# Making half of the u*B products on TensorE and splitting the products by C between whole steps

## The chip, the cores and the metric

The kernel runs on all 8 cores of one Trainium2 chip. Every core runs the same program on its own inputs, with no exchange between them: core 4b + q takes image b and computes one quarter q of its output rows. The metric is the device time of the slowest core in microseconds, as a median of several executions. A core has five engines that run their own instruction lists and meet at semaphores: TensorE (PE, with its weight loads as PEld), VectorE (DVE), ScalarE (ACT), GpSimd (POOL) and SyncE (SP), which here only starts transfers.

## The reference, cut to what matters

The input is x (2, 256, 64, 64), seen as 4096 tokens of 256 channels for each image. The tokens are put in another order by a permutation matrix, normalised over their channels, and run through two selective-scan (Mamba) blocks, one forwards (m1) and one on the reversed sequence (m2), with 512 inner channels and 16 states. The outputs are put back in order and mixed by a final product.

```python
xc = conv_b + sum(xp[:, k:k+ls, :] * conv_w[:, k] for k in range(4))
x = silu(xc);  x_dbl = x @ x_proj;  dt, B, C = split(x_dbl, [16, 32])
delta = softplus(dt @ dt_w + dt_b);  A = -exp(A_log)
def step(h, inp):                       # for each token
    dA = exp(delta_t[:, :, None] * A)
    h = h * dA + (delta_t * x_t)[:, :, None] * B_t[:, None, :]
    return h, einsum('bds,bs->bd', h, C_t)
y = (ys + x * D) * silu(z) @ out_proj
```

What matters here is the inner part. With u = delta * x, each of the 512 channels and 16 states has its own recurrence over the tokens, h[t] = dA[t] * h[t-1] + u[t] * B[state, t], and the output is the sum over the states of h[t] * C[state, t].

## The kernel before, in words

**Units and steps.** A core runs both directions over all 4096 tokens: 16 units (`UNITS`), 8 of each direction, of 512 tokens (T). A unit has 16 steps, g = 16 n + s. A step takes a half of the channels (two blocks of 128, `half`) and a pair of the 16 states: four blocks (b = 0 to 3) of 128 channels x 512 tokens. 256 steps make up the loop; they start at 125.2 us and end at 1867.4 us in the profile.

**One step.** ScalarE writes dA = exp(delta * A) of each block into one of four PSUM banks, `da_ps` (L1133). GpSimd writes u*B for all four blocks in one instruction, 128x2048, to one of five SBUF buffers, `hb[g % RING]` (L1270); B comes broadcast over the partitions by a transfer (`load_b`, ring of 2). VectorE scans each block (L1335): the state runs along the 512 tokens. A scan writes back over its bank or, for the blocks that GpSimd multiplies, into `hb`. VectorE then multiplies two or three of the blocks by C, from the bank into `hb` (L1341), GpSimd the other one or two in place in `hb`, three steps later (`C_LAG`, L1199); `pool_two` says in which steps it takes two. ScalarE saves the last column of each block as the start of the next unit (`save_low`, `save_high`). TensorE turns each block with four transposes that accumulate over the states in `y_ps` (L810, `sum_block`, three steps later, `LAG`), 16 instructions a step; that is how the states are summed. At steps 3 and 11 of a unit it first adds the products x * D (`skips`, L824).

**The rest of the unit.** Beside its steps a unit makes ready the next one: `STEPS` lists TensorE's products, which go through the two banks of `g_ps` in a fixed order and are each taken out by ScalarE (`take`). x0 to x3 are the input projection (L776, 4 instructions each), c0 to c3 the convolution as four diagonal matrices (L786, 8 instructions of 512 columns each), one in each of steps 2 to 5; then silu over 128x2048 (step 5), proj (L792), d0 to d3 (L797) with a softplus of three passes. Other work is spread over the units: the search of the permutation matrices ("f" products, L728, and the checks of ScalarE, L977), the gathers of rows by GpSimd, and the outputs z, y, o of the first direction. `MAKE` and `GRAB` say after which block of a step TensorE makes and ScalarE takes products. Every engine's order is written out by hand; a later instruction never overtakes an earlier one of its own engine.

**What a step waits for.** The bank of a block is free for the next step's exponential when VectorE has read it and ScalarE has saved its last column. The buffer `hb[g % RING]` is free when TensorE has turned it (`summed`). The two loads of B and C run ahead by the rings' sizes.

## Time and profile before

| | us |
|---|---|
| median of 3 runs (lowest, highest) | 1908.65 (1905.81, 1909.76) |
| the profiled execution's own time | 1905.59 |
| its span on the slowest core (7) | 1903.8 |
| spans of the eight cores | 1895.6 to 1903.8 |

| engine of core 7 | busy us | share of the span |
|---|---|---|
| VectorE | 1703.1 | 89% |
| GpSimd | 1733.7 | 91% |
| ScalarE | 1452.0 | 76% |
| TensorE | 1390.6 | 73% |

A busy time is the time in which at least one instruction of the engine runs; neighbours overlap a little, so a mean duration times a count can be more than it. The page also gives the clock that was granted to TensorE, as a share of 2.4 GHz: mean 0.794 on core 7, 0.834 on core 1.

### The profile page before, as it was taken

To read this page: it belongs to the slowest core of one execution; us is meant where nothing else is said; L and a number is where in the kernel's file an instruction comes from. 1 tells how busy PE (TensorE), PEld (TensorE's weight loads), DVE (VectorE), ACT (ScalarE), POOL (GpSimd) and SP (SyncE) were. 2 spreads that over 40 slices of the span, in tenths; PEclk is the share of its full clock that TensorE was granted. 3 is DMA by queue.
4 is the path that set the end of the run, shared out by engine and by line. 5 is a ranking of instruction groups with operands and counts; after the bars stand their busy time and mean duration, and the time that the engine had idled before them with its cause. 6 is when DMAs were issued, how large, how long until landed. Compare 5 with 4: busy or idle time off the path is not lost.

```text
span 1903.8 us, 25032 instructions; the slowest of 8 cores (1895.6 to 1903.8 us)
## 1 busy us (share of the span) xinstructions
PE 1390.6 (73%) x7554; PEld 970.1 (51%) x7554; DVE 1703.1 (89%) x1891; ACT 1452.0 (76%) x3194; POOL 1733.7 (91%) x671
## 2 busy tenths in 40 slices
PE   1667786878868685775879776787879787776565
PEld 1224555555655564444556554555556555545444
DVE  0049999999999999989999999999999999999994
ACT  3367788777877878787887888788887888787763
POOL 0059999999999999999999999999999999999994
PEclk9868896866769697786768888877778777888798
DMA  8858888788888878878878879888888878887542
GB/s 257 288 159 267 248 265 262 224 274 267 245 255 249 268 241 255 252 237 254 250 259 241 258 245 279 255 245 255 251 252 253 258 245 258 264 252 217 179 166 83
DMA packets 149888, 463.22 MB, mean 243 GB/s; under 512 B 19920, under 2 KB 41680, under 8 KB 149744
## 3 DMA queue, kind: packets, MB, share of 16 engines
q1 hardware_dynamic: 141072, 444.59, 75.9%
q0 software_dynamic: 5120, 10.52, 1.9%
q10 hardware_dynamic: 3552, 6.42, 1.0%
q8 instruction: 62, 1.02, 0.2%
q14 instruction: 82, 0.67, 0.1%
HBM read 434.20 MB, written 27.26 MB: 242 GB/s over the span
## 4 chain that ended last, share of the span: by engine, by line
DVE 25%; issue 21%; PE 19%; POOL 13%; ACT 11%; DMA 8%; SPq 1%; DVEq 0%; ACTq 0%; POOLq 0%
DVE da_ps L1335 13%; POOL arena L1270 8%; PE g_ps L786 8%; DVE arena L1341 8%; DMA arena<-bc_scr 6%; PE y_ps L810 4%; POOL arena L1199 3%; ACT da_ps L1133 3%; DVE arena L1335 3%; PE g_ps L776 3%; DVE arena L1314 2%; PE g_ps L797 1%; PE y_ps L824 1%; DMA arena<-spiral_dram 1%; SPq L588 1%
## 5 line engine op out<-in xcount | busy, mean ns | idle before, releaser
L1270 POOL TENSOR_TENSOR arena<-arena 128x2048 f32<-128x2048 f32 x256 | 1159.4, 4529 | 13.4 <-PE y_ps L810 5.4
L1335 DVE TENSOR_TENSOR_SCAN da_ps<-da_ps,arena 128x512 f32<-128x512 f32 x708 | 879.2, 1273 | 59.9 <-ACT da_ps L1133 52.9
L1133 ACT ACTIVATE da_ps<-arena 128x512 f32<-128x512 f32 x1024 | 684.3, 684 | 17.5 <-ACT arena L915 0.5
L810 PEld LDWEIGHTS y_ps<-arena 128*128 128x128 f32 x4096 | 581.4, 167 | 137.0 <-issue 75.5
L810 PE MATMUL y_ps<-arena 128*128 128x128 f32 x4096 | 619.9, 319 | 31.4 <-POOL arena L1199 29.0
L1341 DVE TENSOR_TENSOR arena<-da_ps,arena 128x512 f32<-128x512 f32 x708 | 454.1, 671 | 1.3 <-DMA arena<-bc_scr 1.3
L1199 POOL TENSOR_TENSOR arena<-arena 128x512 f32<-128x512 f32 (+1 forms) x256 | 391.2, 1528 | 10.6 <-ACT arena L1000 6.1
L1335 DVE TENSOR_TENSOR_SCAN arena<-da_ps,arena 128x512 f32<-128x512 f32 x316 | 393.2, 1260 | 0.0
L786 PE MATMUL g_ps<-arena 128*128 128x512 f32 x512 | 256.6, 649 | 6.2 <-ACT arena L925 4.8
L1000 ACT ACTIVATE arena<-da_ps 128x2 f32<-128x2 f32 (+1 forms) x452 | 75.4, 167 | 195.3 <-DVE arena L1341 191.4
L977 ACT ACTIVATE arena<-arena 128x1024 f32<-128x1024 f32 x192 | 200.6, 1045 | 0.2 <-issue 0.2
L797 PE MATMUL g_ps<-arena 16*128 16x512 f32 x128 | 103.6, 944 | 87.8 <-ACT arena L942 79.7
L786 PEld LDWEIGHTS g_ps<-arena 128*128 128x128 f32 x512 | 100.2, 206 | 115.0 <-issue 105.6
L776 PE MATMUL g_ps<-arena 128*128 128x512 f32 x256 | 136.7, 685 | 25.8 <-ACT arena L925 21.5
L728 PE MATMUL g_ps<-arena 128*128 128x2 bf16 x1536 | 48.7, 164 | 132.3 <-issue 99.0
L1240 POOL DMA_INDIRECT arena<-x_tok_dram,rows x32 | 31.6, 987 | 104.1 <-ACT arena L906 100.5
L728 PEld LDWEIGHTS g_ps<-arena 128*128 128x128 bf16 x1536 | 46.7, 101 | 145.1 <-issue 125.5
L824 PE MATMUL y_ps<-arena 128*128 128x128 f32 x512 | 84.4, 329 | 48.2 <-ACT arena L1021 47.9
L824 PEld LDWEIGHTS y_ps<-arena 128*128 128x128 f32 x512 | 78.7, 238 | 58.6 <-issue 54.4
L1007 ACT ACTIVATE arena<-arena 128x1 f32<-128x1 f32 (+1 forms) x256 | 49.2, 192 | 72.8 <-DVE arena L1335 72.7
L776 PEld LDWEIGHTS g_ps<-arena 128*128 128x128 f32 x256 | 54.3, 224 | 88.2 <-issue 60.6
L792 PE MATMUL g_ps<-arena 128*48 128x512 f32 x128 | 82.0, 801 | 22.1 <-issue 22.1
(97 smaller groups left out, 1051.5 us busy)
## 6 DMA issues: line engine op xcount, KB each, us to landing
arena<-bc_scr SPq DMA_DIRECT2D x512, 512.0 KB, 6.6
arena<-spiral_dram SPq DMA_DIRECT2D x216, 512.0 KB, 9.2
arena<-despiral_dram SPq DMA_DIRECT2D x64, 512.0 KB, 7.4
y_scr<-arena SPq DMA_DIRECT2D x32, 512.0 KB, 9.6
xt_scr<-arena ACTq DMA_DIRECT2D x8, 512.0 KB, 8.6
xn_scr<-arena SPq DMA_DIRECT2D x32, 128.0 KB, 9.8
arena<-xt_scr SPq DMA_DIRECT2D x8, 512.0 KB, 9.2
arena<-in_proj_dram SPq DMA_DIRECT2D x2, 512.0 KB, 16.0
```

Of the source, the lines that this page charges most:

```text
L728: m = nc.tensor.matmul(bank[:, 0:2], high, lay.places_bf[:, b], start=(b == 0), stop=(b == NT - 1))
L776: m = nc.tensor.matmul(bank, lay.w_in[:, k, col:col + P], moving, start=(k == 0), stop=(k == KD - 1))
L786: m = nc.tensor.matmul(bank, lay.conv_diag[:, j, a], x_pre[:, j, a:a + T], start=(a == 0), stop=(a == TAPS - 1))
L797: m = nc.tensor.matmul(bank, lay.w_dt[W:W + DTR, j * P:(j + 1) * P], proj[W:W + DTR], start=True, stop=True)
L810: m = nc.tensor.matmul(sums_at(q, b % KH), hb[g % RING][:, b, q * P:(q + 1) * P], ident, is_transpose=True, start=False, stop=last, skip_g ...
L824: m = nc.tensor.matmul(sums_at(q, k), xs[n % 2][:, at, q * P:(q + 1) * P], lay.skip_diag[n // NCH][:, at], start=(k == 0 and q % 2 == 0), ...
L977: nc.scalar.activation(piece, piece, ACT.Exp, scale=-3e38, accum_out=lay.zeros[:, p.cell:p.cell + 1]).then_inc(counted, 1)
L1133: nc.scalar.activation(da_ps[:, b], delta(n, k), ACT.Exp, scale=a_neg[n // NCH][:, k, st:st + 1]).then_inc(da_ready, 1)
L1199: nc.gpsimd.tensor_tensor(h, h, c_bc[g % C_RING][:, T:].unsqueeze(1).to_broadcast([P, BLOCKS - first, T]), ALU.mult).then_inc(hc_pool, 1)
L1270: nc.gpsimd.tensor_tensor(hb[g % RING].rearrange("p (s k) t -> p s k t", s=2), both, rows_b, ALU.mult).then_inc(bu_ready, 1)
L1335: nc.vector.tensor_tensor_scan(h, da_ps[:, b], hb[g % RING][:, b], where[:, st, k:k + 1], ALU.mult, ALU.add).then_inc(scanned, 1)
L1341: nc.vector.tensor_tensor(hb[g % RING][:, b], da_ps[:, b], c_bc[g % C_RING][:, b // 2 * T:(b // 2 + 1) * T], ALU.mult).then_inc(hc_vector, 1)
```

## The change

In half of the steps, those with s % 8 in (2, 3, 6, 7) (`TENSOR_PAIRS`, `by_tensor`), u*B is made by TensorE. The other half are "bank steps".

- Such a TensorE step: GpSimd multiplies a small identity by two rows of B, giving diagonals of 64 tokens and two states interleaved (`scale`, 128x512 for the step, ring of 2). TensorE multiplies turned blocks of u by them (`fill`, 16 matmuls with 64 rows, 128 columns), into the four banks of `da_ps`, where the two states of a channel block lie interleaved over two banks. The exponentials go to SBUF, into `hb`; the scan reads both and writes `hb`. GpSimd multiplies all four blocks by C in one instruction (128x2048).
- A bank step: as before, but VectorE multiplies all four blocks by C, and GpSimd none.
- u is turned by TensorE (`t0` to `t3`, four transposes each) and taken out by ScalarE; B is also made with tokens on the partitions (`bt`, 16 matmuls a unit). u shrinks to one half of the channels, the second half being made in step 6, the first of the next unit in step 14.
- The products of a unit move to the bank steps: c0 and c1 in step 4, c2 and c3 in step 5, silu in step 6, d products in 9 and 13. ScalarE's order is written anew. Blocks are numbered by channel block first, then state. The ring of eye pieces is 7 in place of 8, and the tiles 4 to 7 are turned inside the first two steps.

The core of the diff:

```diff
+TENSOR_PAIRS = (2, 3, 6, 7)
+def by_tensor(g):
+    return g % PAIRS in TENSOR_PAIRS
-EYE_RING = 8
+EYE_RING = 7
-STEPS = {0: [("x0", 1), ("x1", 1)], 1: [("x2", 1), ("x3", 1)], 2: [("c0", 1)], 3: [("c1", 1)], 4: [("c2", 1)], 5: [("c3", 1)],
-         7: [("proj", 1)], 8: [("d0", 1), ("d1", 1)], 13: [("d2", 1), ("d3", 1)]}
+STEPS = {0: [("t0", 0), ("t1", 0), ("x0", 1), ("x1", 1)], 1: [("x2", 1), ("x3", 1)], 4: [("c0", 1), ("c1", 1)],
+         5: [("c2", 1), ("c3", 1)], 8: [("t2", 0), ("t3", 0), ("proj", 1), ("bt", 1)], 9: [("d0", 1), ("d1", 1)],
+         13: [("d2", 1), ("d3", 1)]}
+SOFT_AT = {10: 0, 14: 2}
 def vector_blocks(g):
-    n, s = divmod(g, STEPS_PER_UNIT)
-    return BLOCKS - 2 if s in pool_two(n) else BLOCKS - 1
+    return 0 if by_tensor(g) else BLOCKS
...
+        def fill(g, k, part):
+            n, s = divmod(g, STEPS_PER_UNIT)
+            at = kind_index(g)
+            if part == 0:
+                pe.wait_ge(scaled, at + 1)
+                pe.wait_ge(taken, took("t" + str(s // PAIRS * KH + k), n))
+                wait_block_free(pe, g - 1, 2 * k + 1)
+                if not by_tensor(g - 1):
+                    pe.wait_ge(saved, saves(g - 1) if k else saves(g - 2) + 1)
+            else:
+                pe.wait_ge(filled, FILLS * at + 2 * k + 1)
+            for q in range(2):
+                for h in range(2):
+                    bank = (h + part) % 2
+                    rows_of, tile, first = slice(HT * h, HT * (h + 1)), 2 * bank + q, (q * 2 + h) * 2 * HT
+                    m = nc.tensor.matmul(da_ps[:, 2 * k + bank, first:first + 2 * HT], lay.u_turned[rows_of, tile, k],
+                                         lay.b_diag[at % SCALE_RING][rows_of, tile], start=True, stop=True)
+            m.then_inc(filled, 1)
...
+                if mine:
+                    fill(g, 1, 0)
+                else:
+                    make_some(todo, 2)
+                if s % PAIRS == LAG:
+                    fill(g, 1, 1)
+                    skips(n, s // PAIRS)
+                sum_late(g, 0)
+                if mine and s % PAIRS != LAG:
+                    fill(g, 1, 1)
+                sum_late(g, 1)
+                if mine:
+                    make_some(todo, 2)
+                if following:
+                    fill(g + 1, 0, 0)
+                else:
+                    make_some(todo, len(todo))
+                sum_late(g, 2)
+                if following:
+                    fill(g + 1, 0, 1)
+                sum_late(g, 3)
...
+        def tensor_step(n, s, g, left):
+            if g >= RING:
+                act.wait_ge(summed, g - RING + 1)
+            for b in range(BLOCKS):
+                exponential(g, b)
+            if by_tensor(g - 1):
+                count_one(g)
+                ...
+                save_all(g - 1)
+            else:
+                save_low(g - 1)
+                take_all(left)
+                if s in SOFT_AT and n + 1 < UNITS:
+                    for f in (1, 2):
+                        for j in range(SOFT_AT[s], SOFT_AT[s] + 2):
+                            softplus(f, j, n + 1)
+                count_one(g)
+                if s == SILU_AT:
+                    silu(n)
+                save_high(g - 1)
...
+        def scale(g):
+            n, s = divmod(g, STEPS_PER_UNIT)
+            at, first = kind_index(g), 2 * TC * (s % PAIRS)
+            ...
+            rows_b = lay.b_tok[n % 2][:, first:first + 2 * TC].rearrange("p (s q) -> p q s", s=2).unsqueeze(2)
+            nc.gpsimd.tensor_tensor(lay.b_diag[at % SCALE_RING].rearrange("p q (t s) -> p q t s", s=2),
+                                    lay.ident_half.unsqueeze(1).unsqueeze(3).to_broadcast([P, TC, HT, 2]),
+                                    rows_b.to_broadcast([P, TC, HT, 2]), ALU.mult).then_inc(scaled, 1)
...
         def scan(g, b):
+            if by_tensor(g):
+                if b % 2 == 0:
+                    dve.wait_ge(filled, FILLS * kind_index(g) + b + 2)
+                a, bu = hb[g % RING][:, b], product_block(g, b)
+                h = a
```

## Rows read from the trace of the kernel before

**Rows 1.** The cores: time from first to last instruction, mean granted TensorE clock.
```profile
core 7: 1903.8 us, clock 0.794
```

**Rows 2.** The page, busy time, share of the span and instructions of each engine.
```profile
PE 1390.6 (73%) x7554; PEld 970.1 (51%) x7554; DVE 1703.1 (89%) x1891; ACT 1452.0 (76%) x3194; POOL 1733.7 (91%) x671
```

**Rows 3.** Busy time by stretch (start:end, length, engines, PEclk, DMA share, GB/s): the loop.
```profile
125.20:1867.40 1742.20, 1317.34 (x7114) 927.92 (x7112) 1684.71 (x1841) 1387.66 (x3035) 1700.10 (x647) 0.79 0.80 247
```

**Rows 4.** Groups of instructions: busy us, mean ns of one, idle time before and its releaser.
```profile
L1270 POOL TENSOR_TENSOR arena<-arena 128x2048 f32<-128x2048 f32 x256 | 1159.4, 4529 | 13.4 <-PE y_ps L810 5.4 <-issue 5.2 <-DMA arena<-bc_scr 2.5
L1335 DVE TENSOR_TENSOR_SCAN da_ps<-da_ps,arena 128x512 f32<-128x512 f32 x708 | 879.2, 1273 | 59.9 <-ACT da_ps L1133 52.9 <-POOL arena L1270 6.7 <-issue 0.3
L1133 ACT ACTIVATE da_ps<-arena 128x512 f32<-128x512 f32 x1024 | 684.3, 684 | 17.5 <-ACT arena L915 0.5 <-ACT arena L942 0.4 <-ACT arena L1000 0.2
...
L1341 DVE TENSOR_TENSOR arena<-da_ps,arena 128x512 f32<-128x512 f32 x708 | 454.1, 671 | 1.3 <-DMA arena<-bc_scr 1.3
L1335 DVE TENSOR_TENSOR_SCAN arena<-da_ps,arena 128x512 f32<-128x512 f32 x316 | 393.2, 1260 | 0.0
...
L1199 POOL TENSOR_TENSOR arena<-arena 128x512 f32<-128x512 f32 x196 | 249.5, 1273 | 7.1 <-ACT arena L1000 6.1
...
L1199 POOL TENSOR_TENSOR arena<-arena 128x1024 f32<-128x1024 f32 x60 | 141.7, 2362 | 3.5 <-ACT arena L1007 1.9 <-DMA arena<-bc_scr 1.4
...
L824 PE MATMUL y_ps<-arena 128*128 128x128 f32 x512 | 84.4, 329 | 48.2 <-ACT arena L1021 47.9
```

**Rows 5.** Timeline of VectorE (start us, us, what, count): part of two steps.
```profile
1017.61 2.45 DVE L1335 TENSOR_TENSOR_SCAN arena<-da_ps,arena 128x512 f32<-128x512 f32 x2
1019.98 2.44 DVE L1335 TENSOR_TENSOR_SCAN da_ps<-da_ps,arena 128x512 f32<-128x512 f32 x2
1022.33 1.27 DVE L1341 TENSOR_TENSOR arena<-da_ps,arena 128x512 f32<-128x512 f32 x2
1023.51 1.28 DVE L1335 TENSOR_TENSOR_SCAN da_ps<-da_ps,arena 128x512 f32<-128x512 f32 x1
```

**Rows 6.** Busy time by stretch: steps 0 to 5 of a unit; a part of another.
```profile
1001.60:1045.20 43.60, 42.59 (x178) 27.26 (x177) 43.60 (x47) 34.81 (x73) 42.94 (x16) 0.81 0.80 238
...
249.00:262.00 13.00, 13.00 (x98) 9.02 (x97) 13.00 (x15) 10.65 (x26) 12.71 (x6) 1.00 0.69 233
```

**Rows 7.** Timeline of TensorE in the two stretches of rows 6.
```profile
1022.05 4.38 PE L786 MATMUL g_ps<-arena 128*128 128x512 f32 x8
1026.26 2.31 PE L824 MATMUL y_ps<-arena 128*128 128x128 f32 x16
1028.39 2.28 PE L810 MATMUL y_ps<-arena 128*128 128x128 f32 x16
...
252.78 3.60 PE L786 MATMUL g_ps<-arena 128*128 128x512 f32 x8
256.22 0.94 PE L728 MATMUL g_ps<-arena 128*128 128x2 bf16 x32
257.02 2.03 PE L824 MATMUL y_ps<-arena 128*128 128x128 f32 x16
258.89 1.91 PE L810 MATMUL y_ps<-arena 128*128 128x128 f32 x16
260.64 1.88 PE L786 MATMUL g_ps<-arena 128*128 128x512 f32 x4
```

**Rows 8.** Timeline of TensorE's weight loads ahead of the loop, products of 512 columns.
```profile
89.46 0.20 PEld L792 LDWEIGHTS g_ps<-arena 128*48 128x48 f32 x1 [0.65 <-issue]
...
100.23 0.33 PEld L797 LDWEIGHTS g_ps<-arena 16*128 16x128 f32 x1 [0.52 <-issue]
```

**Rows 9.** Timeline of ScalarE around the silu of a unit.
```profile
1042.60 1.28 ACT L1026 ACT_TABLE_LOAD   x1
...
1047.64 0.17 ACT L1000 ACTIVATE arena<-da_ps 128x2 f32<-128x2 f32 x1
```

More of the change, by code:

```diff
@@ L550, in saves @@
     def saves(g):
[L552 removed]
+        return sum(1 if by_tensor(o) else 2 if vector_blocks(o) == BLOCKS else 3 for o in range(g + 1))
     def delta_half(n, half):
@@ L826, in skips, with make_some, sum_late @@
             m.then_inc(skipped, 1)
+        def make_some(todo, count):
+            for _ in range(min(count, len(todo))):
+                make(*todo.pop(0))
+        def sum_late(g, b):
+            if g >= LAG:
+                sum_block(g - LAG, b)
         for p in plan.first:
@@ L1110, in scalar_program, with take_all, count_one, normalise_one @@
             after("proj", 0)
+            take("bt", 0)
             softplus_pair(0, 0)
             softplus_pair(0, 2)
+        def take_all(products):
+            for p in products:
+                take(*p)
+                after(*p)
+        def count_one(g):
+            if not again and g in COUNT_AT:
+                count(COUNT_AT[g])
+        def normalise_one(g):
+            if not again:
+                for i in range(EARLY_TILES, NT):
+                    if FIND_AT[i] + NORM_LATER == g:
+                        normalise(i)
@@ new lines, in tensor_step @@
+        def tensor_step(n, s, g, left):
[5 more added lines that the diff above has]
+                count_one(g)
+                if s in SUMS_AT:
+                    back, half = SUMS_AT[s]
+                    if n + back >= 0:
+                        for i in range(2):
+                            take_sums(n + back, half, i)
+                save_all(g - 1)
+            else:
+                save_low(g - 1)
[8 more added lines that the diff above has]
+                save_high(g - 1)
+            normalise_one(g)
+            take_all(plan.step(n, s))
@@ new lines, in first_bank_step, with second_bank_step @@
+        def first_bank_step(n, s, g):
+            for b in range(BLOCKS):
+                if g:
+                    if b == 2:
+                        save_all(g - 1)
+                    wait_block_free(act, g - 1, b)
+                exponential(g, b)
+            normalise_one(g)
+            take_all(plan.step(n, s))
+            count_one(g)
+        def second_bank_step(n, s, g):
+            for b in range(BLOCKS):
+                if b == 0:
+                    save_low(g - 1)
+                    act.wait_ge(saved, saves(g - 2) + 1)
+                if b == 2:
+                    save_high(g - 1)
+                    act.wait_ge(saved, saves(g - 1))
+                wait_block_free(act, g - 1, b)
+                exponential(g, b)
+            normalise_one(g)
+            count_one(g)
+            return plan.step(n, s)
@@ L1114, in scalar_program, with silu @@
+        def silu(n):
+            if n + 1 < UNITS:
+                silu_x(n + 1)
+            if not again and n >= NCH:
+                silu_z(n - NCH)
+            if n + 1 < UNITS or not again:
+                nc.scalar.preload_act_table_set("natural_log_exp_and_others")
+            if n == LAST0 - 1:
+                act.wait_ge(made, took("c3", LAST0))
+                taps_on_diagonals(1)
         for n in range(UNITS):
-            front = n + 1 < UNITS
+            left = []
             for s in range(STEPS_PER_UNIT):
-                todo = plan.step(n, s)
```

344 lines of the change are left out of this document (181 added, 163 removed).

## Prediction

> **What bounds the kernel now.** I read the views in this order. First the cores: the slowest is core 7, with a mean granted TensorE clock of 0.794 [rows 1]. Then the busy shares of the page: DVE 89%, POOL 91%, ACT 76%, PE 73% [rows 2]. These are means over a start and a tail too, so I took the stretch of the 256 steps alone, from the first scan at 125.2 us to the end of the last product by C at 1867.4 us [rows 3]: 1742.2 us, with DVE 1684.7, POOL 1700.1, ACT 1387.7 and PE 1317.3 busy. Before it lie 125.2 us and behind it 1903.8 - 1867.4 = 36.4 us. VectorE and GpSimd are both full (97 and 98%), and TensorE looks as if it had 425 us to spare. The groups of instructions [rows 4] show what fills the two: 1024 scans and 708 products by C on VectorE, 256 products u*B of 4529 ns and 256 products by C on GpSimd. The timeline of VectorE [rows 5] gives the prices with the overlap of neighbours taken out: two scans 1019.98 - 1017.61 = 2.37 us, two products 23.51 - 22.33 = 1.18 us, so 1.185 and 0.59 us each.
>
> The view that decides is the last: stretches chosen by what TensorE does. From 1001.6 to 1045.2 us (steps 0 to 5 of a unit, where the next unit's input and convolution products are made) PE is busy 42.6 of 43.6 us at a granted clock of 0.81, and from 249 to 262 us 13.0 of 13.0 us at 1.00 [rows 6]. TensorE's 425 us of slack lie in steps 6 to 15; in steps 0 to 5 it is as full as VectorE.
>
> **VectorE and GpSimd, what goes.** After the change VectorE multiplies 4 blocks by C in 128 steps and none in the other 128: 512 products in place of 708. 196 x 0.59 = 116 us go, and VectorE's own work in the loop falls from 1684.7 to 1569 us. A step without TensorE products (a "bank step", B) is 4 x 1.185 + 4 x 0.59 = 7.1 us of it, one with them (T) 4.73. GpSimd does 128 u*B and 128 products by C of the same 128x2048 size, 256 x 4.53 = 1160 us as now, and instead of the 249.5 + 141.7 us of its present products by C [rows 4] 128 scaled diagonals of 128x512. Their nearest row is the 128x512 product, 1273 ns; 1.27 to 2.4 us each (the 128x1024 row is the upper bound, for the finer access), so 163 to 307 us, and I take 163. GpSimd loses 84 to 228 us and stops being a bound. A scan that reads every second word of PSUM has no row; the two forms there are differ by 13 ns, I take no difference, and 0.1 us either way would be 51 us. Exponentials that go to SBUF: no difference (684 ns each [rows 4]; 0.03 us either way on 512 is 15 us, beside VectorE anyway). 128 of the 512 broadcast loads of B and C go; of the stretches shown the fullest has a DMA share of 0.80, and VectorE waited 1.3 us for them in the whole run [rows 4], so nothing is gained or lost. The ring of eye pieces is one shorter: 0 to 10 us lost, taken as 0, since its readers lag by steps.
>
> **TensorE, what comes.** A T step adds 16 matmuls, each of 64 rows by 128 columns in f32. An f32 matmul of 128 columns stands in the trace as two instructions (the skip products, L824, 16 instructions for 8 matmuls), so 32 instructions. Their price: 16 of them take 1028.39 - 1026.26 = 2.13 us at granted 0.81 and 258.89 - 257.02 = 1.87 us at 1.00 [rows 7], 0.133 and 0.117 us each. That few rows make it no cheaper is in [rows 8]: 512 columns with a 16-row operand (L797) come every 0.52 + 0.33 = 0.85 us, with 128 rows (L792), 11 us earlier, every 0.65 + 0.20 = 0.85 us. So one behind the other a T step's 32 are 3.7 us at 1.00. The code alternates the upper and lower 64 rows; if the second half's matmuls run beside the first's, a group of 8 instructions takes 5 slots, and it is 2.3 us. No row shows that. I take the middle, 3.0 us, and keep both ends: 128 x 3.0 = 384 us (294 to 474).
>
> The Trainium skill, "TensorE: Matmul & The Clock Gate", Part 3 on packing small matmuls, says that matmuls on different row groups run concurrently; with it the sum would be the 294 us. Against this stands "TensorEngine Tiling (Array Packing)", Key Properties: "Changing tiling mode (not just tile) drains the TensorE", and here each group of four such matmuls lies between transposes of all 128 rows, eight changes in a T step; no row shows their price. At 0.2 us a drain (worked out below from the skip products) they would be 1.6 us a T step, 205 us, in place of the 128 us that I take for waits.
>
> The transposes of u are 4 x 4 a unit, 256 x 0.109 = 28 us (0.109 is (260.64 - 258.89) / 16, [rows 7]); the turned B (512 instructions of 16 columns) lies between 0.03 (the 32 bf16 instructions of the search, 257.02 - 256.22 = 0.8 us [rows 7]) and 0.109 us each, 15 to 56 us; I take 35. TensorE's present 1317.3 us at a mean clock of 0.79 are about 1041 us at 1.00. Sum at 1.00: 1041 + 384 + 28 + 35 = 1488 us (1378 to 1599).
>
> At what clock? Stretches in which PE is full were granted 0.81 or 1.00 [rows 6]; their middle, 0.905, makes it 1488 / 0.905 = 1644 us. That alone is over VectorE's 1569.
>
> **Where it bites.** Between the second half of T step 3 and the first of T step 6, VectorE has 4.73 + 2 x 7.1 = 18.9 us of work. TensorE has in its order: the fill of step 3's high pair (about 2.4 us with its waits), 16 skip instructions 1.9, 16 sum transposes 1.75, then c0 and c1 at 3.44 us each (256.22 - 252.78 [rows 7]) where the kernel before has one convolution product a step, 16 sums, c2 and c3, 8 sums 0.9, and the fill of step 6, 2.4: 24.9 us at 1.00, and with the same rows at 0.81 (4.21 us a product) about 30. VectorE stands 6 to 11 us there, in 15 units. ScalarE takes c0 and c1 ahead of step 5's exponentials, so the wait is passed on through it, step 5 first.
>
> **Waits that the change adds.** A fill waits for two scans or two products by C, then once for its own first part: in each of the four places of a T step the last matmul has to drain (mean of one 329 ns [rows 4] against 0.12 between starts, 0.2 us) and a semaphore to pass. Queued behind it on TensorE are the sum transposes and the next products. 0 us if the transposes between the two parts cover it all, 1.6 if no cover; I take 1.0 us a T step, 128 us. In step 6 `save_high`, on which step 6's high fill waits, stands behind the silu on ScalarE: table load, silu, and the table load back end 5.0 us later (1042.60 to 1047.64 [rows 9]). Its like is in VectorE's idle time now (52.9 us behind exponentials [rows 4]); 2.7 us x 15 = 40 us on TensorE. In steps 10 and 14 it stands behind two `d` products taken and four softplus passes, about 4 us against the 3.5 us that VectorE's high blocks cover; 0 to 3 us each, I take 0.7, 22 us. Together 190 us (60 to 340).
>
> **The sum.** Loop 1644 + 190 = 1834 us. Start: its f products come earlier and tiles 4 to 7 are turned inside the loop; the first u*B began at 116.3 us behind them; 0 to 12 us gained, I take 5. Span 120 + 1834 + 36 = 1990 us against 1903.8. The profiled execution itself was 1905.6 us, 1.8 over its span, and the median of the runs shown is 1908.65, 3.1 more. Predicted 1995 us.
>
> **Rivals.** (1) VectorE stays the bound and its saving arrives: the row halves overlap, PE is granted 1.00 throughout as in the full stretch of [rows 6], and its 1378 us fit beside VectorE's. Then the loop is 1569, plus the 57 us that VectorE idles now (1742.2 - 1684.7), plus what the crowded stretch lacks even so: 23.7 - 18.9 = 4.8 us (fills of 1.8 us) x 15 = 72: 1698 us, span 1698 + 156 = 1854 with the earlier start, 1860 as a median. For it: PE busy without a gap was at 1.00 in one stretch, against 0.79 over the loop with its idle time [rows 3, 6]. Against: it needs both, and the other waits at almost nothing. It decides from where TensorE's full stretch gets under some 20 us. (2) The halves don't overlap and each drain counts: 1599 / 0.905 = 1767, + 190 = 1957, + 156 = 2113, 2120 as a median. For it: no row has two matmuls side by side. By the Trainium skill's rule on packing this rival falls. (3) The gains and stalls cancel: VectorE's 116 us are used up by 7 us a unit of new stalls, 1905 us.
>
> A scaled diagonal of 2.4 us changes no case: GpSimd would have 1700.1 - 391.2 + 307 = 1616 us in the loop, which still fits beside 1698.
>
> **How the numbers follow.** The forecast, 0.48, with a range of its own of 1940 to 2060. Rival (1) 0.27, rival (2) 0.20, rival (3) 0.05. Changes over 0.2% (about 4 us) can be told from none here. Slower 0.68, same 0.04, faster 0.28. The range leaves out the worst of (2) and the best of (1): 1840 to 2130 us.
>
> **What would show it.** In the profile after: PE's share of the loop over 88%; VectorE's share under 90%, and the longest waits of its scans in steps 4 to 6 of a unit, for the fills or for exponentials behind c0 and c1; the idle time of TensorE small there. If the 16 matmuls of a T step take under 2.5 us in the timeline, the overlap is real; over 3.5 us, it isn't. Scans of 1.2 us and products by C of 0.6 us should be as now, GpSimd under 90%. Wrong is the forecast if VectorE is still over 95% busy in the loop, or if PE at 1.00 has idle time of its own in steps 4 and 5.

## The result and the profile after

| | before | after |
|---|---|---|
| median of 5 runs, us (lowest, highest) | 1908.54 (1904.52, 1909.76) | 2256.17 (2243.89, 2338.22) |
| the profiled execution's own time, us | 1905.59 | 2251.79 |
| its span on the slowest core, us | 1903.8 | 2249.9 |

The ratio after to before is 1.181 (95% interval 1.178 to 1.185): slower by 348 us. The forecast was 1995 us, slower by 86, with a range to 2130. So the direction was right, and the size was wrong by 261 us, outside the range. In some executions one die ran at a lower granted clock and some per cent longer (here the one of 2338.22 us); the ratio, and every time that is given below, leaves these out.

The cores and the page of the kernel after, as [rows 1, 2]; the last two lines are the page's chain of work that ended last.

```profile
core 5: 2249.9 us, clock 0.840
...
PE 1849.6 (82%) x12418; PEld 1298.1 (58%) x12418; DVE 1609.1 (72%) x1695; ACT 1412.4 (63%) x2950; POOL 1506.3 (67%) x543
...
PE 49%; ACT 27%; issue 10%; DVE 6%; POOL 4%; DMA 3%; SPq 1%; ACTq 0%; POOLq 0%; DVEq 0%
```

No engine is full any more. VectorE lost 94 us of work and fell from 89 to 72% of the span. The loop of 256 steps, as [rows 3]:

```profile
107.80:2208.50 2100.70, 1770.14 (x11935) 1248.82 (x11936) 1590.43 (x1645) 1349.97 (x2796) 1475.10 (x520) 0.84 0.58 173
```

VectorE stands 2100.7 - 1590.4 = 510 us in the loop, where before it stood 57.5. That is the whole result: -94 us of work, +453 us of waits, -12 us for start and tail together (107.8 + 41.4 in place of 125.2 + 36.4). The chain of work that ended last lies for 49% of the span on TensorE, 27% on ScalarE and 6% on VectorE: it goes through the engines that VectorE waits for. Who it waits for is in the groups of instructions, as [rows 4]:

```profile
L1540 DVE TENSOR_TENSOR_SCAN da_ps<-da_ps,arena 128x512 f32<-128x512 f32 x512 | 630.1, 1276 | 305.7 <-ACT da_ps L1158 235.0 <-POOL arena L1466 67.7 <-ACT arena L1133 3.0
L1540 DVE TENSOR_TENSOR_SCAN arena<-arena,da_ps 128x512 f32<-128x512 f32 x512 | 621.9, 1265 | 203.4 <-PE da_ps L911 196.1 <-ACT arena L1158 6.1 <-ACT arena L1133 0.2
...
L1466 POOL TENSOR_TENSOR arena<-arena 128x2048 f32<-128x2048 f32 x128 | 580.7, 4536 | 584.4 <-PE y_ps L887 560.0 <-DMA arena<-bc_scr 24.3
L1401 POOL TENSOR_TENSOR arena<-arena 128x512 f32<-128x512 f32 x128 | 158.0, 1235 | 0.0
...
L911 PE MATMUL da_ps<-arena 64*128 64x128 f32 x4096 | 453.2, 350 | 227.8 <-ACT arena L1133 220.7 <-DVE arena L1540 3.6
```

The first two rows are the scans of bank steps and of TensorE steps (B and T steps below). In B steps they wait for exponentials (235 us) and for GpSimd's u*B (68), in T steps for the fill (196). Each producer waits in its turn: the fill 221 us for ScalarE's saved columns (L1133), u*B 560 us for a state buffer that TensorE has turned (L887). The waits form a ring through four engines. Not all of this idle time reaches a scan: of the 221 us, 3.7 us a unit lie before the third group of step 6, where VectorE waits too, but 3.4 and 4.4 before the first groups of steps 2 and 14, where the first scan waits 0.9 and 0.8; and of GpSimd's 560 the scans see some 70 to 80.

Two places hold over a third of it. I took VectorE's idle time ahead of each scan, by step and block of a unit, and by which of the scan's inputs was made last (this rule puts 229 us on exponentials, 80 on u*B and 198 on fills, near the releasers in the rows above). The largest of the means over 16 units are 6.8 us before the first scan of step 9 (5.9 of it for the exponential), 4.9 us before the third scan of step 6 (the fill), 3.1 in step 5, 2.8 in step 1; the others are at most 2.4. The first two are 187 of the 507 us. The timeline of the kernel after (start us, us, what, count, idle before and its releaser) shows the place in step 6 first, then step 9:

```profile
1485.01 1.28 ACT L1169 ACT_TABLE_LOAD   x1
...
1488.75 1.28 ACT L1329 ACT_TABLE_LOAD   x1
1490.05 0.17 ACT L1133 ACTIVATE arena<-da_ps 128x2 f32<-128x2 f32 x1
...
1490.36 1.23 PE L911 MATMUL da_ps<-arena 64*128 64x128 f32 x8 [3.90 <-ACT arena L1133]
...
1493.91 2.45 DVE L1540 TENSOR_TENSOR_SCAN arena<-arena,da_ps 128x512 f32<-128x512 f32 x2 [5.43 <-PE da_ps L911]
...
1497.73 4.54 POOL L1466 TENSOR_TENSOR arena<-arena 128x2048 f32<-128x2048 f32 x1 [12.35 <-PE y_ps L887]
...
1505.41 5.33 PE L869 MATMUL g_ps<-arena 128*48 128x512 f32 x8 [1.93 <-ACT arena L1068]
1510.67 3.75 PE L863 MATMUL g_ps<-arena 128*128 128x16 f32 x32
...
1514.45 0.29 ACT L1072 ACTIVATE arena<-g_ps 128x64 f32<-128x64 f32 x1 [3.02 <-PE g_ps L863]
...
1516.59 2.47 DVE L1540 TENSOR_TENSOR_SCAN da_ps<-da_ps,arena 128x512 f32<-128x512 f32 x2 [6.41 <-ACT da_ps L1158]
```

Step 6: the silu between its two table loads holds back the save of the high columns (L1133) until 1490.05; the fill stands 3.9 us for it, the scan 5.4, and GpSimd's next u*B 12.4, as the transposes that free its buffer stand behind the fill. Step 9: proj (L869, 5.33 us, most of it at the lower clock) and the turned B (L863, 3.75 us) run one after the other; ScalarE takes both (L1072) before it makes step 9's exponentials, and the scan stands 6.4 us.

### The profile page after: what moved, and what is told of

Read it like the earlier page. It is cut to its first block, busy times and chain, and to the rows that moved or that the text cites. A ratio compares the mean times of both kernels' runs of the same rounds, so it can differ in the third digit from the quotient of the medians.

```text
span 2249.9 us, 33788 instructions; the slowest of 8 cores (2226.8 to 2249.9 us)
## 1 busy us (share of the span) xinstructions
PE 1849.6 (82%) x12418; PEld 1298.1 (58%) x12418; DVE 1609.1 (72%) x1695; ACT 1412.4 (63%) x2950; POOL 1506.3 (67%) x543
## 4 chain that ended last, share of the span: by engine, by line
PE 49%; ACT 27%; issue 10%; DVE 6%; POOL 4%; DMA 3%; SPq 1%; ACTq 0%; POOLq 0%; DVEq 0%
PE da_ps L911 15%; PE y_ps L887 13%; ACT da_ps L1158 7%; PE g_ps L851 6%; ACT arena L1158 5%; ACT arena L1110 4%; PE g_ps L869 3%; PE g_ps L841 3%; PE g_ps L863 3%; PE y_ps L924 2%; DVE arena L1540 2%; DVE da_ps L1540 2%; POOL arena L1380 2%; POOL arena L1466 2%; PE g_ps L793 1%
## 5 line engine op out<-in xcount | busy, mean ns | idle before, releaser
L1540 DVE TENSOR_TENSOR_SCAN da_ps<-da_ps,arena 128x512 f32<-128x512 f32 x512 | 630.1, 1276 | 305.7 <-ACT da_ps L1158 235.0
L1540 DVE TENSOR_TENSOR_SCAN arena<-arena,da_ps 128x512 f32<-128x512 f32 x512 | 621.9, 1265 | 203.4 <-PE da_ps L911 196.1
L887 PE MATMUL y_ps<-arena 128*128 128x128 f32 x4096 | 681.5, 310 | 9.9 <-POOL arena L1380 9.9
L911 PE MATMUL da_ps<-arena 64*128 64x128 f32 x4096 | 453.2, 350 | 227.8 <-ACT arena L1133 220.7
L887 PEld LDWEIGHTS y_ps<-arena 128*128 128x128 f32 x4096 | 515.5, 157 | 150.4 <-issue 101.1
L911 PEld LDWEIGHTS da_ps<-arena 64*128 64x128 f32 x4096 | 341.5, 231 | 343.9 <-issue 334.7
L1158 ACT ACTIVATE da_ps<-arena 128x512 f32<-128x512 f32 x512 | 331.4, 679 | 23.6 <-DVE arena L1540 18.8
L1158 ACT ACTIVATE arena<-arena 128x512 f32<-128x512 f32 x512 | 326.7, 711 | 28.4 <-PE y_ps L887 25.7
L1547 DVE TENSOR_TENSOR arena<-da_ps,arena 128x512 f32<-128x512 f32 x512 | 324.7, 676 | 0.0
L1401 POOL TENSOR_TENSOR arena<-arena 128x512 f32<-128x512 f32 x128 | 158.0, 1235 | 0.0
L869 PE MATMUL g_ps<-arena 128*48 128x512 f32 x128 | 77.5, 762 | 38.3 <-ACT arena L1068 34.1
L1391 POOL TENSOR_TENSOR arena<-arena 128x1024 f32<-128x1024 f32 x32 | 75.8, 2370 | 23.1 <-DVE arena L1512 23.1
```

Of the source, the lines that this page charges most:

```text
L869: m = nc.tensor.matmul(bank[0:W + DTR], lay.w_proj[:, k], xs[n % 2][:, k], start=(k == 0), stop=(k == KI - 1))
L887: m = nc.tensor.matmul(sums_at(q, b // 2), hb[g % RING][:, b, q * P:(q + 1) * P], ident, is_transpose=True, start=False, stop=last, skip_g ...
L911: m = nc.tensor.matmul(da_ps[:, 2 * k + bank, first:first + 2 * HT], lay.u_turned[rows_of, tile, k], lay.b_diag[at % SCALE_RING][rows_of, ...
L1158: nc.scalar.activation(where[:, b], delta(n, k), ACT.Exp, scale=a_neg[n // NCH][:, k, st:st + 1]).then_inc(da_ready, 1)
L1401: nc.gpsimd.tensor_tensor(lay.b_diag[at % SCALE_RING].rearrange("p q (t s) -> p q t s", s=2), lay.ident_half.unsqueeze(1).unsqueeze(3).to_ ...
L1540: nc.vector.tensor_tensor_scan(h, a, bu, where[:, k, st:st + 1], ALU.mult, ALU.add).then_inc(scanned, 1)
```

## The experiments

"Exp", "u*B" and "fill" below are VectorE's idle time before scans in the loop in us, by the input made last (core of the trace). "Clock" is the mean granted clock of that core.

| kernel | us | PE busy, clock | exp | u*B | fill |
|---|---|---|---|---|---|
| after | 2256 | 1850, 0.84 | 229 | 80 | 198 |
| e1 one row half | 2544 | 2227, 0.69 | 345 | 19 | 433 |
| e2 one tap | 2202 | 1686, 0.83 | 181 | 105 | 170 |
| e3 save first | 2159 | 1807, 0.86 | 246 | 71 | 97 |
| e4 late takes | 2190 | 1819, 0.85 | 85 | 167 | 185 |
| e5 u*B first | 2252 | 1851, 0.84 | 244 | 28 | 232 |
| e6 = e3 + e4 | 2085 | 1770, 0.88 | 83 | 164 | 89 |
| e7 = e6 + e5 | 2110 | 1770, 0.88 | 90 | 78 | 196 |
| e8 full rows | 2163 | 1687, 0.85 | 174 | 105 | 137 |
| e9 = e6, one tap | 2072 | 1661, 0.84 | 96 | 163 | 74 |
| e10 halves in turn | 2260 | 1852, 0.84 | 216 | 92 | 202 |
| e11 = e6, 6 buffers, 5 pieces | 2125 | 1806, 0.87 | 166 | 28 | 191 |
| e13 = e6, 5 pieces | 2230 | 1788, 0.86 | 272 | 90 | 125 |
| e14 = e6, light TensorE | 2036 | 1558, 0.83 | 106 | 166 | 26 |
| e15 = e6, light GpSimd | 2029 | 1763, 0.89 | 90 | 47 | 154 |
| e16 = e6, both light | 1929 | 1501, 0.86 | 96 | 29 | 74 |

The kernel before took 1909 to 1923 us beside these. All but e12 and e17 rest on one time each, and the kernel before alone differs by 14 us between these groups of runs, so a difference under some 20 us can't be told from none here.

### What a fill costs: e1, e8, e10

**e1** leaves out the lower 64 rows of every product, so half of u*B is missing.

```diff
-                for h in range(2):
+                for h in range(1):
```


> The changed kernel with only the upper 64 rows' matmuls of each fill (h = 0): 16 instructions of a T step in place of 32, half of u*B left out. In the changed kernel a group of 8 takes 0.65 us at granted clock 1.00; 4 should take 0.43. Theory T (TensorE's amount of work sets the time): 0.22 x 4 x 128 = 113 us less work at 1.00, 130 us at 0.84, so 2256 falls to about 2125 us. Theory W (it is waits in the fixed orders of ScalarE and TensorE): a fill is answered 0.4 us sooner in the places where VectorE waits for it, 4 or 5 a unit, so 20 to 50 us less, 2205 to 2235 us.

It took 2544 us, 288 more than after. Both expectations missed, since both took fewer matmuls to be no worse. TensorE in e1 (its core, then its timeline at the lower clock level) and in after at the same level:

```profile
core 4: 2542.2 us, clock 0.692
...
1011.83 1.22 PE L911 MATMUL da_ps<-arena 64*128 64x128 f32 x4
1012.98 1.12 PE L887 MATMUL y_ps<-arena 128*128 128x128 f32 x4
```
```profile
1021.88 1.23 PE L911 MATMUL da_ps<-arena 64*128 64x128 f32 x8 [7.25 <-ACT arena L1133]
1023.04 1.11 PE L887 MATMUL y_ps<-arena 128*128 128x128 f32 x4
...
1000.35 0.72 PE L911 MATMUL da_ps<-arena 64*128 64x128 f32 x8
1001.00 0.66 PE L887 MATMUL y_ps<-arena 128*128 128x128 f32 x4
1001.59 0.71 PE L911 MATMUL da_ps<-arena 64*128 64x128 f32 x8
```

From start to start four instructions of one half take 12.98 - 11.83 = 1.15 us, eight of both halves 1.16. So the two row halves run side by side, and the second costs nothing. TensorE's work at full clock, taken as busy time times mean clock, is nearly the same in both kernels (2227 x 0.692 = 1541 us, 1850 x 0.84 = 1554); what differs is the granted clock, 0.69 for 0.84. That the clock made the 288 us is argued from this: VectorE, ScalarE and GpSimd have the same busy time as in after (within 6 us), and no run changes the clock alone. Why it was granted less, no run here tells. The Trainium skill, "TensorE: Matmul & The Clock Gate", Part 3, says that matmuls on different row groups run concurrently. The trace agrees, with four instructions in 1.15 us and eight in 1.16.

**e8** has the same count as e1, with all 128 rows in each (half of each product is left out, and the diagonal is wrong).

```diff
-                for h in range(2):
+                for h in range(1):
-                    rows_of, ... = slice(HT * h, HT * (h + 1)), ...
+                    rows_of, ... = slice(0, P), ...
```


> As the run with half of the fills (16 instructions a T step in place of 32, half of u*B left out), but each matmul has all 128 rows instead of 64. The half fills took 2544 us at a granted clock of 0.69, though they have fewer instructions; four of them took 1.15 us at the lower clock level, as much as eight of the alternating ones. If that is what matmuls of 64 rows on one half cost (weight load and product no longer overlap, and the clock falls), then here four take 0.85 us at the lower level and 0.43 at 1.00, the clock is back at 0.84 or more, and the time is 2080 to 2150 us. If it is the missing half of the data or the order of the four alone, the time stays above 2400 us.

It took 2163 us, just above what was expected. In its timeline no group pays for a change:

```profile
1014.55 0.61 PE L911 MATMUL da_ps<-arena 128*128 128x128 f32 x4
1015.00 0.60 PE L887 MATMUL y_ps<-arena 128*128 128x128 f32 x4
1015.43 0.61 PE L911 MATMUL da_ps<-arena 128*128 128x128 f32 x4
```

A group of four slots takes 0.45 us and the four transposes 0.43; in after (1000.35 on) the same four slots take 0.65 and the transposes 0.59. Going from full rows to halves and back costs 0.20 + 0.16 = 0.36 us, four times in a T step: 1.4 us at full clock, 184 us over the loop if it counted in full each time. It doesn't: TensorE's work at full clock falls by 115 us from after to e8 (1554 to 1687 x 0.853 = 1439), and the time by 93. In after's single records the instructions start in pairs, 3 to 7 ns apart, and the pairs every 0.11 us, as fast as full rows; as one half's instructions never start so in e1, a pair is one of each half. The extra lies at the changes, where two starts in a row are 0.16 to 0.22 us apart in place of 0.11. The Trainium skill, "TensorEngine Tiling (Array Packing)", Key Properties, says that a change of mode drains TensorE; the trace agrees that a change costs time, about 0.18 us.

**e10** orders the two halves one after the other (`for h` outside `for q`).

> The changed kernel with the loops over row halves and tiles exchanged: both matmuls of the upper half, then both of the lower, the same 32 instructions a T step. The half fills (4 instructions of one half) took 1.15 us at the lower clock level, as long as 8 alternating. If the row halves overlap only when they alternate, a group of 8 takes 4 of its 7 neighbours one behind the other: 0.65 us at 1.00 becomes 1.1 to 1.3, 230 to 330 us more of TensorE's time, and by both theories at least half of it is seen: 2370 to 2600 us, the clock as low as in the half fills (0.70). If the order within a group is indifferent, 2250 us.

It took 2260 us, no change; expected was far more. Its group of eight, to the start of the next transposes, takes 8.52 - 7.36 = 1.16 us as in after:

```profile
1007.36 1.23 PE L911 MATMUL da_ps<-arena 64*128 64x128 f32 x8 [0.45 <-ACT arena L1133]
1008.52 1.11 PE L887 MATMUL y_ps<-arena 128*128 128x128 f32 x4
```

In its single records the instructions start in pairs too, 14 to 41 ns apart. So the overlap isn't lost by a coarser alternation.

### The amount of TensorE's work, and the crowded steps: e2, e12

**e2** makes one conv tap of four (the convolution is wrong): `for a in range(TAPS - 1, TAPS)`.

> The changed kernel with one of the four taps of the convolution, three left out: each of c0 to c3 takes 0.86 us at 1.00 in place of 3.44. Theory T: 10.3 us a unit less at 1.00, 12.3 at 0.84, x 16 = 195 us less: about 2060 us. Theory W: only VectorE's stalls in steps 4 to 6 that hang on c0 to c3 go (1.3 + 3.1 + 1.2 us a unit by the trace): 85 us less, about 2170 us.

2202 us: TensorE has some 155 us less at full clock (1554 against 1686 x 0.83), and the time falls by 54. That is far from the 195 of theory T, but short of the 85 of W too: of the 5.6 us a unit that VectorE stands before the first scans of steps 4 to 6, 4.2 stayed. In step 5 the wait for the exponential, behind ScalarE's takes of c0 and c1, went from 1.5 us to none, and the one for u*B rose from 1.6 to 2.3. The crowded stretch is one wait in a row of them.

**e12** is the kernel before with c0 and c1 in step 4, c2 and c3 in step 5, as the change has them.

> The kernel before with its convolution products moved as in the change: c0 and c1 in step 4, c2 and c3 in step 5, nothing else. By my forecast's step on the crowded stretch TensorE's work in steps 4 and 5 is 2 x (6.9 + 1.75) = 17.3 us at 1.00 against 13.0 us of VectorE's, less in steps 2 and 3, so what is needed is only that VectorE's next exponentials wait behind the takes: 2 to 5 us a unit, 30 to 80 us more, 1940 to 1990 us. If TensorE's lag is taken up by the three steps between a scan and its turn, no change, 1910 us.

1937.3 us (1935.3 to 1944.2), ratio 1.015 (1.013 to 1.018): 28 us, just under the lower edge of 30. Its scans wait longer for exponentials than in [rows 4], 90.3 us for 52.9, nearly all of it before the first scan of step 6 (4.4 us a unit, 2.2 in the kernel before), not of step 5 as the forecast had it:

```profile
L1335 DVE TENSOR_TENSOR_SCAN da_ps<-da_ps,arena 128x512 f32<-128x512 f32 x708 | 880.7, 1276 | 96.6 <-ACT da_ps L1133 90.3 <-POOL arena L1270 5.9 <-issue 0.3
```

### The order of ScalarE and GpSimd: e3 to e7, e9

**e3** saves the high columns first in the T steps that follow a B step.

```diff
             else:
                 save_low(g - 1)
+                save_high(g - 1)
                 take_all(left)
...
-                save_high(g - 1)
```


> The changed kernel with one edit of ScalarE's order: in T steps after a bank step, save_high (on which the fill of the high pair waits) stands ahead of the softplus passes, the count and the silu. No work changes. Theory T: no change, 2250 us. Theory W: the 4.9 us a unit that VectorE stands before the third block of step 6 fall to about 1, and those of steps 10 and 14 (0.1 and 0.5) go: 60 to 80 us less, 2175 to 2195 us.

2159 us, 97 less; the stall in step 6 fell from 4.9 to 0.1 us a unit (77 us in all), and the scans' waits for fills from 196 to 96:

```profile
L1540 DVE TENSOR_TENSOR_SCAN arena<-arena,da_ps 128x512 f32<-128x512 f32 x512 | 618.9, 1264 | 119.5 <-PE da_ps L911 96.3 <-ACT arena L1158 22.2 <-ACT arena L1133 0.2
```

**e4** lets ScalarE take proj and the turned B after the first two scans' exponentials of step 9 (and the second product of steps 0 and 4 later too).

```diff
-            take_all(plan.step(n, s))
+            now = 1 if s in (0, 4) else 0 if s == 8 else len(todo)
+            take_all(todo[:now])
...
+            return todo[now:]
...
+                if b == 1:
+                    take_all(late)
```


> The changed kernel with another edit of ScalarE's order: in the first bank step of each pair it takes t products after its second exponential, and leaves the last products of the step (x1; c1; proj and bt) to the next step, where it takes them behind the first two exponentials. No work changes. Theory T: no change, 2250 us. Theory W: VectorE's stalls before steps 1, 5 and 9 (2.8, 3.1 and 6.8 us a unit) fall by half or more: 100 to 160 us less, 2090 to 2155 us.

2190 us, 66 less. The stall in step 9 fell from 6.8 to 3.7 us a unit and the waits for exponentials from 229 to 85, but those for u*B rose from 80 to 167: of the 144 us, 87 were handed to the next producer.

**e5** puts GpSimd's u*B before its product by C in the second B step of a pair.

```diff
-                if g >= C_LAG:
+                bank_pair = g > 0 and not by_tensor(g) and not by_tensor(g - 1)
+                if g >= C_LAG and not bank_pair:
                     times_c(g - C_LAG)
...
+                if g >= C_LAG and bank_pair:
+                    times_c(g - C_LAG)
```


> The changed kernel with one edit of GpSimd's order: in the second bank step of a pair it makes u*B (and the scaled diagonal) ahead of the product by C of three steps before. No work changes. Theory G (VectorE waits for a GpSimd chain u*B, diagonal, product by C, u*B of 14.8 us, begun only when TensorE frees a buffer): the 80 us of scan waits put down to u*B fall to about 20: 40 to 60 us less, about 2200 us. Theory T (TensorE's amount of work): no change, 2250 us. If the exponentials of steps 1, 5 and 9 come late anyway, they hide most of it: above 2230 us.

2252 us, no change: u*B waits fall by 52 us, the two others rise by 49.

**e6** is e3 and e4 together.

> The changed kernel with both edits of ScalarE's order (save_high first, and the late takes). Alone they gave 2159 and 2190 us against about 2252. If the waits are separate the gains add: 97 + 62 = 160 us, 2095 us. If they only hand the wait on (the late takes already moved it from exponentials to u*B), less than 120 us, 2135 us or more. Theory T, that TensorE's work is the bound, would leave it near 2150 us.

2085 us: 172 less than after, where the single edits gave 97 and 66. They are two separate causes, and their gains add. It is the fastest of the variants that leave nothing out, and still 166 us behind the kernel before on its chip (1919).

**e7** adds e5's order to e6.

> All three edits of order: save_high first, late takes, u*B first. With the exponentials out of the way the 166 us of scan waits for u*B in the run of the late takes should now go too: 1980 to 2020 us. If TensorE's work is the floor (its busy time in the loop at clock 1.00 is 1487 us, at 0.87 it is 1710), it ends at 2000 us or above with TensorE over 93% busy.

2110 us, missed: it is no faster than e6; u*B waits fall by 86 us and fills' rise by 107.

**e9** is e6 with one conv tap (wrong convolution).

> Both edits of ScalarE's order and one tap of the convolution in place of four (three left out). One tap alone gave 2202 against about 2252 us, the two edits 2085. Theory W (the waits are what is paid, TensorE's amount of work is not): again some 50 us less, 2030 to 2045. Theory T2 (TensorE's work comes to the fore once ScalarE's order is mended): the 12 us a unit of product time that go now count in full or nearly, 150 to 190 us less, 1895 to 1935.

2072 us, 13 less, and the kernel before took 10 us less beside it (1909 for 1919): no change that counts. PE's busy time fell by 108 us, less than the work that went, as its clock was granted at 0.84 in place of 0.88. TensorE's sum in the crowded steps is not what holds e6.

### Rings: e11, e13, e17

**e11** gives e6 a sixth state buffer, and takes the room from the permutation pieces.

```diff
-RING = 5
+RING = 6
-EYE_RING = 7
+EYE_RING = 5
```


> The two edits of ScalarE's order, and six h buffers in place of five, paid for with five eye pieces in place of seven. u*B then waits for the step six before to be turned, not five. Theory G (GpSimd stands at the buffers that TensorE frees late, 316 us before u*B in the run of both edits, and begins its chain late): the scan waits for u*B (164 us) fall under 60: 1960 to 2010 us. If five eye pieces are too few, waits for the search products eat it: above 2060 us.

2125 us, 40 over e6, where a gain of 75 or more was expected. Even the loss isn't firm: in its other execution cores 0 to 3 took 2046 to 2068 us, and those of e6 2068 to 2083. **e13** has the second edit alone.

> The kernel with the outputs saved first on ScalarE and the late takes (2084.55 us), with the ring of the transposed input tiles cut from 7 to 5 and everything else kept, the five state buffers too: the control of the run with six state buffers (2124.85 us), which had both edits. Theory S (the sixth buffer itself hurts, as it lets GpSimd run ahead of what the other engines can follow): 2075-2095 us, no change, with the scans waiting 150-175 us behind u*B as before. Rival E (the shorter ring of input tiles holds up TensorE or GpSimd's gathers, and that cost the 40 us): 2110-2140 us.

(What the text calls input tiles are the permutation pieces, and the outputs saved first are the high columns.) 2230 us: rival E in direction, with 145 us where it expected 25 to 55. So five pieces cost some 145 us and the sixth state buffer gave some 105 back (140 and 90 if each time is put against the kernel before beside it; one execution each). e11 alone would have led to the wrong verdict on the buffer. TensorE in e13 stands 205 us for the pieces' loads, in e6 34 (waits: total us, times, longest):

```profile
PE g_ps L793 <- DMA arena<-despiral_dram: 148.9, 44, 10.1
...
PE g_ps L793 <- DMA arena<-spiral_dram: 55.7, 29, 8.0
```

The pieces are loaded by SyncE (L655), in one queue with the rows of C (L734), which wait for GpSimd's product by C. In after that queue's waits begin with:

```profile
SPq L734 <- POOL arena L1380: 1620.7, 126, 22.8
```

**e17** is the kernel before with the change's own cut, 8 to 7 pieces.

> The kernel before with one edit of the change alone: seven slots for the permutation pieces instead of eight (EYE_RING). On the changed kernel's base 7 to 5 slots cost 145 us, through TensorE standing 205 us for these pieces' DMAs. Theory N (seven slots still cover the reload, as TensorE stands 50 to 53 us for them in both traces): 1905-1925 us, no change to +0.5%. Rival P (the eighth slot is worth half of what the two others were): 1960-1990 us, and TensorE stands over 90 us for these DMAs.

1939.7 us (1937.3 to 1949.4), ratio 1.011 (1.009 to 1.013): 21 us, between the two expectations, so both missed. TensorE stands 90 us for the pieces, as rival P expected; in the kernel before it is 33, not the 50 to 53 that the expectation gives. The forecast took 0 for this edit (0 to 10). First e17, then the kernel before:

```profile
PE g_ps L728 <- DMA arena<-despiral_dram: 52.4, 14, 6.0
PE g_ps L728 <- DMA arena<-spiral_dram: 37.9, 18, 7.6
```
```profile
PE g_ps L728 <- DMA arena<-spiral_dram: 32.2, 16, 8.8
```

### What holds e6: e14, e15, e16

**e14** is e6 with e8's fill and e2's tap, **e15** is e6 with GpSimd's product by C on 1024 of its 2048 columns, **e16** has both (the parts named are left out or wrong). The edit of e15, whose row of C is cut to match:

```diff
-... hb[g % RING].rearrange("p (k s) t -> p k (s t)", k=KH)
+... hb[g % RING].rearrange("p (k s) t -> p k (s t)", k=KH)[:, :1]
```


> The same base (2084.55 us) with TensorE made light in both places: 16 instead of 32 instructions for u*B in a T step, each on all 128 rows (half of each product is left out and half the diagonal is wrong), and one of four conv taps. TensorE's own work falls from some 1487 to about 1230 us at clock 1.00. Theory T (TensorE's latency inside the ring of waits is what is left: short fills end earlier, so each T step gains 1.3-2 us of 128): 1900-1960 us. Theory W (what is left stands in the fixed orders and in GpSimd's chain of about 14.8 us a pair of steps, which a light TensorE does not shorten): 2010-2060 us.

> The same base (2084.55 us) with GpSimd's product by C in each T step on the first half of its columns (128x1024 instead of 128x2048, about 2.3 instead of 4.54 us; the other half is not multiplied by C). GpSimd's busy time falls by 128 x 2.25 = 290 us, TensorE's stays. Theory W (GpSimd's chain is what hands the waits on): the scans' waits behind u*B (164 us) fall to under 60 us, the time to 1960-2020 us. Theory T (TensorE or the orders around it hold the ring): 2060-2085 us, as GpSimd stood idle 316 us behind TensorE anyway.

> Both edits together: a light TensorE (16 full-row instructions for u*B, one conv tap) and GpSimd's product by C on half of its columns (the same parts of the work left out as in these two). It bounds what is left of the waits when both neighbours of VectorE are quick: if the orders themselves (ScalarE's groups, TensorE's order) hold the kernel, 1950-2020 us; if the two engines' durations do, 1800-1880 us, near VectorE's own 1590 us plus start and tail of some 150 us and a remainder of waits like the 60 us of the kernel before.

2036, 2029 and 1929 us. The light TensorE alone gives 49 us, as W expected; the light GpSimd 55, its u*B waits at 47 as W said, but the time 9 us over W's range. Both together give 156, more than the two apart, and end between the two cases expected. Here too the clock took a part back: e14 was granted 0.83 on its core, e6 0.88. GpSimd's u*B and the scans in e6, then the same in e16:

```profile
L1548 DVE TENSOR_TENSOR_SCAN da_ps<-da_ps,arena 128x512 f32<-128x512 f32 x512 | 630.1, 1276 | 235.0 <-POOL arena L1474 157.4 <-ACT da_ps L1158 68.9 <-ACT arena L1133 3.1
L1474 POOL TENSOR_TENSOR arena<-arena 128x2048 f32<-128x2048 f32 x128 | 581.5, 4543 | 411.1 <-PE y_ps L887 316.0 <-DMA arena<-bc_scr 88.6 <-PE da_ps L911 6.5
```
```profile
L1548 DVE TENSOR_TENSOR_SCAN da_ps<-da_ps,arena 128x512 f32<-128x512 f32 x512 | 629.4, 1275 | 98.3 <-ACT da_ps L1158 32.2 <-issue 31.7 <-POOL arena L1474 31.5
L1548 DVE TENSOR_TENSOR_SCAN arena<-arena,da_ps 128x512 f32<-128x512 f32 x512 | 614.7, 1262 | 107.4 <-PE da_ps L911 71.3 <-ACT arena L1158 34.2 <-ACT arena L1133 1.9
```

Even with two light engines VectorE waits some 200 us, and the time is no better than before (1929 to 1923). So in this arrangement the change has no gain to give, even with work left out. That what remains is the fixed orders and the latency of the two engines between which a state buffer goes round is the reading that fits these runs; no run divides it.

## Why the prediction was wrong, point by point

- **VectorE's and GpSimd's own work: right.** VectorE has 1590 us in the loop (forecast 1569), scans are 1265 and 1276 ns, so reading every second PSUM word costs nothing. The scaled diagonal is 1235 ns (1270). GpSimd is busy for 67%, under the 90% that was named.
- **TensorE's sum: right in total, and by chance in its largest term.** 1770 x 0.84 = 1487 us at full clock, forecast 1488. In the stretch shown at full clock a T step's fill took four slots a group, less than the five of "the halves run side by side", and changes of mode of 0.36 us. That is 2.6 us and 0.6 more on the transposes, 3.2 in all against the 3.0 taken as a middle of 2.3 and 3.7 (over the loop it is less, as e8 shows). By the "under 2.5, over 3.5" test, 2.6 us left it open; e1 settled that they overlap. The turned B is 66 us at the clocks granted, at 0.84 55 us for 35, the end of its bounds.
- **The clock: missed.** 0.905 was the middle of two full stretches; granted was 0.84 in the loop, where TensorE was busy for 84%, not the 88% or more that was named. In the forecast's frame that is 1770 - 1644 = 126 us.
- **The waits: missed, and this is the step that failed.** The forecast made TensorE the bound (1644 us) and added 190 us (60 to 340) for "waits that the change adds". TensorE idles 331 us in the loop, 141 more. With the clock's 126 this is the whole 267 us of the loop. But the frame was wrong, that TensorE's work sets the time and each wait adds to it: some 155 us less of TensorE's work gives 54 us, or 13 on top of e6 (e2, e9), while two changes of ScalarE's order with no work less give 172 (e6). The sum that holds is VectorE's 1590 us plus its 510 us of waits, for exponentials, u*B and fills that stand behind other work in their engines' orders.
- **Silu before the saved columns:** forecast 2.7 us a unit on TensorE (40 us), measured 4.9 on VectorE, and worth 97 us in all (e3). The place and the mechanism were right, the price under half of the true one. 77 of the 97 us are this one place; the rest is spread over other fills. GpSimd's buffer, which the same late save holds up too, has little part in it: the scans' waits for u*B fell by 9 us.
- **Proj and the turned B ahead of step 9's exponentials: no term at all.** 6.8 us a unit; e4 gets 66 us back, and what is left at step 9 in e6, 3.7 us a unit, is a wait for u*B. The forecast put a price on TensorE's 35 us for the turned B, and not on who waits behind its take on ScalarE.
- **State buffers: no term.** A T step's exponentials go to the state buffer, so it is taken earlier, and GpSimd stands 560 us for the turned ones. A sixth one is worth some 90 to 105 us (e11 against e13).
- **The ring of pieces: 0 taken, 21 us measured** (e17), on the kernel before.
- **The crowded steps 4 to 6:** forecast 6 to 11 us a unit, measured 1.3 + 3.1 + 1.2 = 5.6. They were not the longest waits: 9 and the second half of 6 were. And with three of four taps gone, 4.2 of the 5.6 us stayed (e2), so TensorE's backlog there was not what made most of them. Done alone to the kernel before the move costs 28 us (e12).
- **Start:** 17.4 us earlier (5 taken, 12 the bound); tail 5 us longer.
- **Rivals.** (1) fell, although its first condition held: the halves do overlap. (2) came nearest in time (2120), but by luck: it held that the halves don't overlap, and they do; only its drains were real. (3) fell. All three, and the forecast, kept the waits at what one engine's list gives.

Open: why the clock was granted 0.84 here and 0.69 in e1; and how the last 166 us of e6 divide, since the light engines' gains don't add (49 and 55 apart, 156 together). A sixth state buffer with all seven pieces wasn't tried; e11 took its room from two of them.

## What to carry to other kernels

When a change turns a step in which one engine feeds VectorE into one in which four engines pass a buffer round, don't add up the busiest engine: follow one buffer through all its owners, and for each new wait list what stands ahead of the awaited instruction in its engine's own order (a silu with its table loads, a take of two long products). Each such place costs its own length in every unit, and the stall may be passed round; removing a wait pays only if the next producer is not as late, so try each edit alone and together. When an experiment needs room from another ring, run the cut alone as well.

## What the runs showed of the hardware that I had not expected

- Two f32 matmuls of 64 rows, on the upper and the lower half, run side by side: their instructions start 3 to 7 ns apart at full clock, and eight take 1.16 us where four of one half take 1.15 (after and e1, lower clock level). In the other order the starts are 14 to 41 ns apart and the eight take as long (e10).
- A change between 64-row and 128-row matmuls costs 0.16 to 0.20 us at full clock (0.65 and 0.59 us a group against 0.45 and 0.43 in e8); over the whole kernel it came to some 115 us of TensorE's time.
- With one half of the rows used and nearly the same TensorE work (1541 and 1554 us at full clock), the granted clock was 0.69 in place of 0.84, and the kernel took 288 us longer (e1).
